# One attention tower on 8 cores: Q and K products between the projections, a gather by rows, M behind the recursion, two low parts by TensorE

## The chip, the cores and the metric

The kernel runs on all 8 cores of one Trainium2 chip, each with 8 of the 64 sequences. Nothing passes between cores. The metric is the device time in microseconds of the slowest core, the median over several runs. Engines are named as in the profile: PE is TensorE, DVE VectorE, ACT ScalarE, POOL GpSimd, SP SyncE.

## The reference

For each sequence (250 tokens of 128 channels) a convolution with signs only, an attention whose scores mix three kinds, and a gated set of experts:

```python
xq, kq = ste_sign(x), ste_sign(kernel)
h = (conv_general_dilated(xq, kq, (1,), 'VALID') + bias - moving_mean) * rsqrt(moving_var + 1e-3) + beta
...
qkv = (layernorm(h) @ w_qkv.T + b_qkv)               # 8 heads of 8
qgr, _ = jnp.linalg.qr(q)
kgr, _ = jnp.linalg.qr(k)
attn_grass = jnp.einsum('bhnd,bhmd->bhnm', qgr, kgr) ** 2 * grassman_scale
dots = jnp.einsum('bhnd,bhmd->bhnm', q, k)
a = jnp.concatenate([dots * scale, dots ** 2 * riem_scale, attn_grass], axis=1)
a = jnp.einsum('oc,bcnm->bonm', conv_w, batchnorm(a)) + conv_b
out = jnp.einsum('bhnm,bhmd->bhnd', softmax(a), v)
h = h + out @ w_proj.T + b_proj
...
h = h + chosen_expert(gelu(layernorm(h) @ W1 + b1))   # softmax gate, the best of 8
```

## The kernel before, in words

Each engine has its own instruction list, written by hand, with a semaphore for every hand-over. There is no planner: the order in the code is the order on the engine. The 8 sequences (248 tokens each behind the convolution) are worked in 4 pairs.

**Front** (`front_tensor`, `front_scalar`, `front_gpsimd`, `front_vector`), pair by pair (p = 0 to 3). DVE takes signs of x (POOL those of p = 2), PE turns them (`turn_x`) and convolves (`conv`), DVE scales to `h_all` and takes mean and variance (`norms`), ACT the root (`deviation`), DVE the inverse, POOL centres and normalises to `z` (`norm`). PE turns `z` (`turn_z`), ACT and DVE split it in a high part `zh` and a low part `zl`. SP restacks both into `zs` by DMA. PE projects to q and k (`project`), ACT keeps them (`qk`, `tops`), PE forms the Gram matrices (`grams`), and DVE masks their 8x8 blocks into `own` (`own_blocks`). `keep_busy` are products whose result nobody reads.

**The recursion.** The QR decompositions are replaced by Gram matrices. PE gathers the blocks of all pairs, one 8x8 block for each of 128 partitions (`gather`, 32 passes), and likewise the top 8 rows of q and k (`gather_tops`). DVE runs `grassmann` on them: a triangular recursion of 7 steps (PIVOTS), a square root by ACT, products and sums into `q8`, a second recursion of 8 steps with signs, and products of the K and Q factors into `mm_`, which it spreads over heads (`spread`, in two halves, L1960). PE turns these into M (`m_products`, L1115). DVE splits M into `mch` and `mcl` and expands both under the mask `bmask` into `mbh` and `mbl` (12 pieces), the weights of the products G1 to G3.

**Prologue of the first pair.** The features of pair 0 are the products Q1 to Q3, K1 to K3, V and G1 to G3 (`feature`, L945 and L946; V is L957), each in a PSUM bank of its own by `FIRST_BANKS`. Exact low parts of `qs`, K1, K2, K3, the expert weights (three thirds), `w1` and `y_bias` are formed by PE as whole minus high part (`rest`, L1075 and L1076), alternating between two banks, and copied out by ACT (`keep_rest`, L1362). Then PE runs 13 filling products (L1067), the M products, 4 more, G1 to G3, and 17 more.

**Slots.** 16 slots for each pair: PE forms scores of 3 tiles with high and low parts (`scores`, L998), DVE the maximum, ACT the exponential, PE turns and multiplies with V. The score tiles `fx` are mixed by ACT and DVE (`mixed`, L1690), their high parts `Fh` copied, their low parts `Fl` formed by POOL (5 of 6 tiles) or DVE (tile 2 of 6). Behind them the epilogue does experts and output.

What sets the order around the change is thus the list of each engine: an instruction that waits holds all behind it on its engine.

Of the kernel before, what the change touches and what calls it, by code (L numbers as in the profile page):

```python
# [31 lines left out]
FT = 3  # L32
# [25 lines left out]
def audio_tower(nc, x, packs, out):  # L58
# [5 lines left out]
    with ExitStack() as ctx:  # L64
# [81 lines left out]
        own = prod[:].rearrange("p i j k -> p (i j k)").rearrange("p (b h j) -> p b h j", b=B, h=H)  # L146
        tops = probT[0:D].rearrange("p a m j n -> p (a m j n)")[:, 0:2 * B * C].rearrange("p (k b c) -> p k b c", k=2, b=B)
        pool_filled = sem("pool_filled")
        tops_ready, own_ready, gathered = sem("tops_ready"), sem("own_ready"), sem("gathered")
        mixing_step = sem("mixing_step")  # L150
        GATHER_BANK, TOPS_BANK, M_BANK, O_BANK = 4, 5, 2, 6
# [22 lines left out]
        with ExitStack() as st:  # L174
            for pack in ("chan", "kconv", "weights", "wf"):
# [21 lines left out]
            qk = sb("qk", [NT, NTILE, 2 * C], stack=st)  # L197
# [15 lines left out]
            ident_ready, kq_ready, sgn_ready, sgn2_ready, qkb_low = (  # L213
                sem("ident_ready"), sem("kq_ready"), sem("sgn_ready"), sem("sgn2_ready"), sem("qkb_low"))
# [12 lines left out]
            HI_WQK, HI_BIAS, HI_Q, HI_KV = range(1, 5)  # L227
            POOL_ZEROS_DONE, POOL_OFFSET_DONE, POOL_WQK_DONE, POOL_Q_DONE, POOL_KV_DONE = 2, 7, 8, 9, 10
# [31 lines left out]
            def front_tensor(pe, product, gather):  # L260
# [6 lines left out]
                def turn_x(p):  # L267

                    if p == 2:
                        pe.wait_ge(sgn2_ready, 1)  # L270
                    else:
                        pe.wait_ge(sgn_ready, min(p + 1, NP - 1))
# [52 lines left out]
                def grams(p):  # L325

                    pe.wait_ge(qk_kept, p + 1)
                    for b in (2 * p, 2 * p + 1):
                        for t in range(2):
                            for k in range(2):  # L330
                                at = slice(k * C, (k + 1) * C)
                                mm = pe.matmul(ps[at, X_BANK + p, (b - 2 * p) * C:(b - 2 * p + 1) * C], qk[:, 2 * b + t, at],
                                               qk[:, 2 * b + t, at], start=t == 0, stop=t == 1)
                    mm.then_inc(gram_ready, 1)

# [9 lines left out]
                turn_x(2)  # L345
                keep_busy(2, 3)
                turn_x(3)
                keep_busy(1, 3)
# [1760 lines left out]
```

## Time and profile before

| what | value |
|---|---|
| median of 3 runs | 324.95 us (323.84 to 325.69) |
| the profiled execution | 324.69 us |
| its span, slowest core (core 3) | 322.9 us |
| spans of the 8 cores | 320.9 to 322.9 us |
| PE busy | 295.3 us (91%) |
| DVE busy | 261.9 us (81%) |
| ACT busy | 220.4 us (68%) |
| POOL busy | 187.9 us (58%) |
| DMA | 5.19 MB in 6517 packets |

Busy shares are means over the whole span. The front and the recursion take the first fifth of it, the slots most of the rest; an engine that is busy 91% over all may wait long in one of them. Spans are counted from the first to the last instruction of a core; the time of an execution is a little more.

### The profile page before, as it was taken

The numbers are of one execution on the slowest core, as the hardware profiler recorded it, in microseconds if no ns is written. First come the engines' busy times: TensorE is split into PE (matmuls) and PEld (weight loads), VectorE is DVE, ScalarE is ACT, GpSimd is POOL, SyncE is SP. The second block draws the span as 40 slices with busy tenths as digits, with TensorE's granted clock in tenths as the row PEclk, the third lists the DMA queues.
The fourth block names the chain that finished last, engine by engine and source line by source line (L and its number), as shares of the span: only waits on it lengthen the run. The fifth ranks groups of instructions, "written<-read, shape, count | busy, mean of one in ns | idle before, by whom it ended". The sixth has DMA issues, their size and how long they took to land.

```text
span 322.9 us, 6795 instructions; the slowest of 8 cores (320.9 to 322.9 us)
## 1 busy us (share of the span) xinstructions
PE 295.3 (91%) x2496; PEld 258.1 (80%) x2496; DVE 261.9 (81%) x604; ACT 220.4 (68%) x448; POOL 187.9 (58%) x227
## 2 busy tenths in 40 slices
PE   7779896988799999999999989999999999899990
PEld 2557563668698998898898889899799999699990
DVE  2555881499998999999999999899999882668885
ACT  3455644476878888787787878778788769838440
POOL 7552000079756588756676785647654753247895
PEclk9999567899999999999999999999999999999997
DMA  7723000000000000000000000000000000000003
GB/s 170 233 66 63 0 1 2 0 2 2 0 0 2 2 0 4 0 2 2 0 2 1 2 0 3 0 3 3 0 2 2 1 2 0 3 0 2 0 4 61
DMA packets 6517, 5.19 MB, mean 16 GB/s; under 512 B 4589, under 2 KB 5973, under 8 KB 6485
## 3 DMA queue, kind: packets, MB, share of 16 engines
q1 hardware_dynamic: 5753, 4.19, 5.1%
q10 hardware_dynamic: 732, 0.58, 0.7%
q8 instruction: 20, 0.33, 0.4%
q14 instruction: 12, 0.10, 0.1%
HBM read 3.24 MB, written 0.51 MB: 12 GB/s over the span
## 4 chain that ended last, share of the span: by engine, by line
PE 57%; DVE 19%; issue 9%; POOL 7%; ACT 5%; DMA 2%; ACTq 0%; DVEq 0%; POOLq 0%
PE ps L998 24%; PE ps L921 6%; PE ps L1013 6%; DVE fx L1690 5%; POOL Fl L1495 4%; PE ps L1028 4%; DVE Fh L1699 4%; PE ps L1075 2%; DVE nmax L1786 2%; DMA xt<-in_x 2%; PE ps L1067 1%; PE ps L918 1%; PE ps L945 1%; PE ps L976 1%; PE ps L946 1%
## 5 line engine op out<-in xcount | busy, mean ns | idle before, releaser
L1495 POOL TENSOR_TENSOR Fl<-fx,Fh 128x496 fp32r<-128x496 f32 x80 | 102.5, 1286 | 63.7 <-DVE Fh L1699 61.6
L998 PE MATMUL ps<-fkh,Fh 128*124 128x248 f32 x384 | 71.1, 294 | 1.2 <-ACT Fh L1358 0.8
L1690 DVE SCALAR_TENSOR_TENSOR fx<-fg,mix,ps 128x496 f32<-128x496 f32 x96 | 68.7, 720 | 0.7 <-ACT ps L1218 0.6
L998 PE MATMUL ps<-fkh,Fl 128*124 128x248 f32 x384 | 65.7, 279 | 3.7 <-POOL Fl L1495 3.4
L1218 ACT ACTIVATE ps<-fq,mix 128x496 f32<-128x496 f32 x96 | 65.4, 683 | 5.0 <-DVE mcl L1970 3.8
L998 PE MATMUL ps<-fkl,Fh 128*124 128x248 f32 x384 | 64.7, 277 | 0.0
L1282 ACT ACTIVATE prob<-ps,nmax 124x248 f32<-124x248 f32 x128 | 52.7, 466 | 12.0 <-DVE nmax L1786 11.8
L998 PEld LDWEIGHTS ps<-fkh,Fl 128*124 128x124 f32 x384 | 53.0, 185 | 5.2 <-POOL Fl L1495 4.8
L998 PEld LDWEIGHTS ps<-fkh,Fh 128*124 128x124 f32 x384 | 53.6, 186 | 3.8 <-ACT Fh L1358 1.2
L1291 ACT COPY probT<-ps 124x496 f32<-124x496 f32 x62 | 35.6, 573 | 29.5 <-PE ps L1013 28.9
L1699 DVE CAST Fh<-fx 128x496 fp32r<-128x496 f32 x90 | 55.6, 618 | 0.0
L998 PEld LDWEIGHTS ps<-fkl,Fh 128*124 128x124 f32 x384 | 52.9, 185 | 0.0
L1786 DVE TENSOR_REDUCE nmax<-ps 124x2 f32<-124x496 f32 x64 | 42.7, 667 | 10.5 <-PE ps L998 10.3
L1013 PE MATMUL ps<-masks,prob 124*124 124x124 f32 x256 | 38.5, 272 | 0.8 <-ACT probT L1291 0.8
L1013 PEld LDWEIGHTS ps<-masks,prob 124*124 124x124 f32 x256 | 28.2, 138 | 7.2 <-issue 6.4
L1028 PE MATMUL ps<-probT,vx 124*9 124x248 f32 x256 | 16.4, 374 | 0.4 <-DVE probT L1668 0.4
L1478 POOL TENSOR_TENSOR fg<-fg 124x256 f32<-124x256 f32 (+2 forms) x16 | 15.3, 956 | 0.6
L921 PE MATMUL ps<-wlh,Fl 128*124 128x264 f32 (+1 forms) x64 | 13.0, 284 | 0.0
L921 PE MATMUL ps<-wll,Fh 128*124 128x264 f32 (+1 forms) x64 | 12.9, 282 | 0.0
L921 PE MATMUL ps<-wlh,Fh 128*124 128x264 f32 (+1 forms) x64 | 12.9, 282 | 0.0
L1568 POOL TENSOR_TENSOR vx<-oT,late 124x256 f32<-124x256 f32 x1 | 0.7, 737 | 20.3 <-DVE mbl L779 20.3
L1633 DVE SCALAR_TENSOR_TENSOR fg<-late,pick,ps 124x512 f32<-124x512 f32 x16 | 12.0, 748 | 0.6
(266 smaller groups left out, 526.1 us busy)
## 6 DMA issues: line engine op xcount, KB each, us to landing
xt<-in_x SPq DMA_DIRECT2D x3, 224.0 KB, 6.1
late<-in_late SPq DMA_DIRECT2D x1, 644.0 KB, 10.3
oT<-in_wall SPq DMA_DIRECT2D x1, 520.0 KB, 10.8
zs<-zh SPq DMA_DIRECT2D x8, 62.0 KB, 2.1
zs<-zl SPq DMA_DIRECT2D x8, 62.0 KB, 2.1
out_dram<-h_all SPq DMA_DIRECT2D x4, 112.0 KB
wf<-in_wf SPq DMA_DIRECT2D x1, 416.0 KB, 8.8
weights<-in_weights SPq DMA_DIRECT2D x1, 256.0 KB, 7.4
```

Source lines behind the costliest of these rows:

```text
L921: mm = pe.matmul(dst, hp[:, g % 2, c, at:at + NT], w_[:, c, lo:hi], start=False, stop=hp is hidh and w_ is wlh and c == 1)
L998: mm = pe.matmul(dst, F_[:, u % 2, o, ft, b * N + t * NT:b * N + (t + 1) * NT], k_[:, par, ft, b * N:(b + 1) * N], start=n == 0, stop=n == ...
L1013: mm = pe.transpose(ps[0:NT, T_BANK, at:at + NT], prob[:, tb, o, mt * NT:(mt + 1) * NT], ident[0:NT, 0:NT])
L1028: mm = pe.matmul(ps[SLOT * j:SLOT * j + VW, O_BANK, b * N:(b + 1) * N], vx[:, par, 2 * b + mt, OG * og + j, :], probT[:, b, mt, j, :], sta ...
L1218: nc.scalar.activation(part(n), fq[:, (par + shift) % 2, ft, :], ACT.Copy, scale=mix[:, 0, ft, head:head + 1]).then_inc(part_ready, 1)
L1282: ins = nc.scalar.activation(prob[:, sp_, o, :], ps[0:NT, score_bank(S), o * N:(o + 1) * N], ACT.Exp, bias=nmax[:, sp_, o:o + 1])
L1291: nc.scalar.copy(probT[:, b, :, j:j + UH, t * NT:(t + 1) * NT], ps[0:NT, T_BANK, 0:2 * UH * NT].rearrange("p (m o n) -> p m o n", m=2, o=U ...
L1478: gp.tensor_tensor(chosen[:, k, 0:m, 0:n], chosen[:, k, 0:m, 0:n], chosen[:, k, 0:m, n:2 * n], ALU.add).then_inc(halved, 1)
L1495: gp.tensor_tensor(Fl[:, u % 2, o, ft, :], fx[:, k % 4], Fh[:, u % 2, o, ft, :].bitcast(F32), ALU.subtract).then_inc(lo_ready[True], 1)
L1690: nv.scalar_tensor_tensor(out=fx[:, k % 4], in0=fg[:, (par + shift) % 2, ft, :], scalar=mix[:, 1, ft, head:head + 1], in1=part(n), op0=ALU ...
L1699: nv.tensor_copy(Fh[:, u % 2, o, ft, :], fx[:, k % 4]).then_inc(hi_ready, 1)
L1786: nv.tensor_reduce(nmax[:, sp_], ps[0:NT, score_bank(S), 0:PW].rearrange("p (o n) -> p o n", o=UH), AX.X, ALU.max, negate=True).then_inc(n ...
```

## The change

- **Front.** POOL no longer takes signs; it places the identity `gw`, and does the products of the mixing factors (`mixing_products`), which stood on DVE. `norm` is parted into `center` and `norm`, `norms` into `features`, `moment_sums` and `mean_variance`, and the parts are interleaved in another order. PE's filling products between projections go, and in their places stand Q1, Q2, Q3, K1, K2 and K3.
- **Gather by rows.** `own` is laid out with the row j outermost, so that the 64 weights of a gather product lie side by side. `tops` and its copies go; `gather_tops` reads `qk` itself, in a new layout, and stands right behind the gather.
- **Rests.** K2's and K3's stand ahead of the experts', in three banks instead of two. ACT copies the high parts of K2 and K3, `w1` and `y_parts` and the rest of `qs` ahead of the square root.
- **The second recursion.** K2's and K3's products are no longer inside it, and the multiply into `tmp` doesn't wait for `signed`.
- **M.** Two sets of products: a wide one, masked by multiplying with 16 columns of the identity, directly readable as the 12 pieces of pair 0; DVE copies and subtracts from PSUM. A narrow one, behind G3, for the other pairs (`mch` by ACT, `mcl` by DVE, expansions by POOL as before). 10 filling products stand ahead of the wide set.
- **Low parts.** Those of tiles 2 and 5 of the first unit are formed by PE (`difference`) and copied by DVE.

```diff
-        own = prod[:].rearrange("p i j k -> p (i j k)").rearrange("p (b h j) -> p b h j", b=B, h=H)
+        own = prod[:].rearrange("p i j k -> p (i j k)").rearrange("p (j b h) -> p j b h", j=D, b=B)
...
                 conv(3)
+                turn_z(1)
                 project(0)
-                turn_z(1)
+                project(1)
                 grams(0)
-                keep_busy(2, 1)
-                project(1)
-                pe.wait_ge(zs_in[0], 64)
-                pe.wait_ge(act_hi, HI_Q)
-                pe.wait_ge(pool_step, POOL_Q_DONE)
-                product(T_Q1)
+                project_q(0, T_Q1)
                 turn_z(2)
+                project_q(1, T_Q2)
                 grams(1)
-                keep_busy(2, 2)
+                project_q(0, T_Q3)
+                turn_z(3)
                 project(2)
-                pe.wait_ge(own_ready, 1)
-                product(T_Q2)
-                turn_z(3)
+                project_q(2, T_K1)
+                project(3)
                 grams(2)
-                keep_busy(3, 3)
-                project(3)
-                product(T_Q3)
+                project_q(0, T_K2)
                 grams(3)
-                keep_busy(2, 3)
+                project_q(3, T_K3)
                 gather()
...
-                                                   own[at].rearrange("p b h j -> p (b h j)")[:, j:B * C:D], dmask[at],
+                                                   own[at, j].rearrange("p b h -> p (b h)"), dmask[at],
...
-                                                   tops[:, half].rearrange("p b c -> p (b c)")[:, j:B * C:D],
+                                                   qk[0:D, 0, half].rearrange("p b c -> p (b c)")[:, j:B * C:D],
...
-                        for d in range(5, D):
-                            pe.wait_ge(b_step, SIGNS_BEGUN + 4 * d)
-                            keep_busy(3)
-                        keep_busy(4)
-                        pe.wait_ge(rest_free, RESTS_TAKEN[R_K3])
-                        m_products()
-                        keep_busy(4)
+                        pe.wait_ge(b_step, SIGNS_BEGUN + 4 * (D - 1))
+                        keep_busy(4, FILL_BANK)
+                        pe.wait_ge(b_step, SIGNED)
+                        keep_busy(6, FILL_BANK)
+                        pe.wait_ge(rest_free, RESTS_TAKEN[R_WALL + 2])
+                        m_products(2 * H, ident[0:BH, 0:2 * H], wide_ready)
                         for k in (T_G1, T_G2, T_G3):
+                            if k == T_G3:
+                                pe.wait_ge(rest_free, RESTS_TAKEN[R_Y])
                             product(k)
-                        keep_busy(8)
-                        for n in range(FT):
-                            pe.wait_ge(mixed_ready, n + 1)
-                            keep_busy(3)
-                        pe.matmul(ps[:, O_BANK, 0:PW], w1l[C:, 0, 0:128], zs[C:, 0], start=True, stop=True)
+                        keep_busy(4, M_BANK)
+                        pe.wait_ge(mixed_ready, 1)
+                        m_products(B, bmask[0:BH, 0:B], m_ready)
+                        pe.wait_ge(mixed_ready, 2)
+                        keep_busy(2, FILL_BANK)
+                        difference(0)
...
+                    def difference(n):
+
+                        k = LOWS_BY_PE[n]
+                        pe.wait_ge(mixed_ready, k + 1)
+                        if n:
+                            pe.wait_ge(lo_ready[False], n)
+                        dst = ps[:, LOW_BANK, 0:PW]
+                        pe.matmul(dst, ident[:], fx[:, k % 4], start=True, stop=False)
+                        pe.wait_ge(hi_ready, k + 1)
+                        pe.matmul(dst, minus[:], Fh[:, 0, k // FT, k % FT, :], start=False, stop=True
+                                  ).then_inc(difference_ready, 1)
...
-                            link(nv.scalar_tensor_tensor(out=signed[:, d:d + 1], in0=pivot, scalar=-0.5, in1=pivot,
-                                                         op0=ALU.is_ge, op1=ALU.add))
+                            beside(nv.scalar_tensor_tensor(out=signed[:, d:d + 1], in0=pivot, scalar=-0.5, in1=pivot,
+                                                           op0=ALU.is_ge, op1=ALU.add))
...
-                        for at, n in ((slice(0, D), D), (slice(D, 12), 12 - D)):
-                            nv.tensor_copy(mch[:, :, at], m_rows[:, :, 0:n]).then_inc(m_split, 1)
...
-                            for piece in pieces(n):
-                                expand_piece(nv, 0, n, *piece).then_inc(piece_ready, 1)
+                            nv.tensor_copy(high_part, wide[:, :, :, sh:sh + D]).then_inc(piece_ready, 1)
+                            dve.wait_ge(piece_ready, 2 * n + 1)
+                            nv.tensor_tensor(low_part[0:C], wide[0:C, :, :, sh:sh + D], high_part[0:C].bitcast(F32),
+                                             ALU.subtract).then_inc(piece_ready, 1)
```

PE ahead of M, before: two rests of K (`kx`), 13 filling products (L1067), the M products (L1115), four more fillings, and the first G product.

```order
L1075 MATMUL ps<-kx,masks 128x496
L1076 MATMUL ps<-fkh,minus 128x496
L1067 MATMUL ps<-zs,whi 128x496 x13
L1115 MATMUL ps<-masks,probT 64x8 x16
L1067 MATMUL ps<-zs,whi 128x496 x4
L951 MATMUL ps<-qs,mbh 128x248
```

PE ahead of M in the changed kernel: the last rests are those of `w1` and the biases, then ten filling products (L1134) and the wide M products (L1193).

```order
L1155 MATMUL ps<-y_parts,minus 65x256
L1154 MATMUL ps<-late,masks 65x264
L1155 MATMUL ps<-y_parts,minus 65x264
L1134 MATMUL ps<-zs,whi 128x496 x10
L1193 MATMUL ps<-masks,probT 64x16 x24
L1012 MATMUL ps<-qs,mbh 128x248
```

The K rests have moved ahead of the experts', three fillings are gone, and M has 24 products of 16 columns instead of 16 of 8.

ACT round the square root (`rs`), before: the root directly behind the high part of K1 (`fkh`), then the table load and the copies.

```order
L1354 CAST fkh<-kx 128x496
L1377 ACTIVATE rs<-gw 128x8
L1379 ACT_TABLE_LOAD
L1379 ACTIVATE exp_table<-masks 128x1
L1362 CAST qs<-ps 64x496
L1382 CAST wlh<-oT 128x1040
```

ACT round the square root in the changed kernel: the rest of `qs` comes from PE's `rest`.

```order
L1432 CAST fkh<-kx 128x496 x3
L1455 CAST w1h<-late 128x256
L1456 CAST y_parts<-late 65x520
L1440 CAST qs<-ps 64x496
L1460 ACTIVATE rs<-gw 128x8
L1462 ACT_TABLE_LOAD
```

Five copies now stand between the high part of K1 and the root: two more high parts, `w1h`, `y_parts` and the rest of `qs`.

## Rows read from the trace of the kernel before

**Rows 1.** Cores: span and mean granted clock of two of them.

```profile
core 3: 322.9 us, clock 0.961
...
core 5: 320.9 us, clock 0.973
```

**Rows 2.** Timeline of PE, cores 3 and 5: start, duration (us), line, shapes, idle before.

```profile
60.07 1.10 PE L1115 MATMUL ps<-masks,probT 64*64 64x8 f32 x32
61.10 1.17 PE L1067 MATMUL ps<-zs,whi 128*128 128x496 f32 x4
...
57.91 1.10 PE L1115 MATMUL ps<-masks,probT 64*64 64x8 f32 x32
```

**Rows 3.** Timeline of DVE, core 3, the recursion.

```profile
31.93 0.22 DVE L1871 COPY gw<-ps 128x64 f32<-128x64 f32 x1 [0.91 <-PE ps L1094]
...
36.71 0.69 DVE L1887 TENSOR_TENSOR prod<-ps,gw 128x512 f32<-128x512 f32 x1 [0.52 <-PE ps L1105]
...
40.17 0.73 DVE L1851 SCALAR_TENSOR_TENSOR kx<-ps,late,oT 128x496 f32<-128x496 f32 x1
40.82 0.15 DVE L1934 SCALAR_TENSOR_TENSOR signed<-q 128x1 f32<-128x1 f32 x1
...
41.12 0.16 DVE L1943 RECIPROCAL inv_pivot<-signed 128x1 f32<-128x1 f32 x1
...
49.07 0.42 DVE L1960 TENSOR_TENSOR probT<-mm_,masks 64x256 f32<-64x256 f32 x1
```

**Rows 4.** Timeline of PE, core 3, from the first projection to the rests.

```profile
16.46 0.35 PE L319 MATMUL ps<-qkb,ones 65*124 65x256 f32 x1 [0.46 <-DVE zl L624]
...
17.49 0.38 PE L304 MATMUL ps<-masks,z 124*128 124x124 f32 x2
18.33 0.69 PE L332 MATMUL ps<-qk 124*64 124x64 f32 x16 [0.46 <-ACT qk L418]
...
20.80 0.39 PE L945 MATMUL ps<-zs,whi 128*128 128x496 f32 x1
...
21.25 0.38 PE L304 MATMUL ps<-masks,z 124*128 124x124 f32 x2
...
29.70 2.09 PE L1094 MATMUL ps<-masks,prod 64*64 64x8 f32 x32
...
40.96 0.41 PE L957 MATMUL ps<-whi,zs 128*124 128x64 f32 x1 [2.00 <-DVE kx L1851]
...
42.63 2.00 PE L1075 MATMUL ps<-kx,masks 128*128 128x496 f32 x2
...
44.85 1.00 PE L1075 MATMUL ps<-oT,masks 128*128 128x348 f32 x2
...
47.39 0.60 PE L1075 MATMUL ps<-late,masks 128*128 128x256 f32 x2
```

**Rows 5.** Timeline of ACT, core 3.

```profile
29.55 0.60 ACT L1344 ACTIVATE fq<-qa 64x496 f32<-64x496 f32 x1
```

**Rows 6.** Windows, cores 3 and 5: busy of PE, PEld, DVE, ACT, POOL, granted clock, DMA.

```profile
45.00:46.00 1.00, 1.00 (x5) 0.66 (x4) 0.86 (x6) 0.57 (x1) 0.00 (x0) 0.82 0.03 8
...
47.00:48.00 1.00, 1.00 (x5) 0.66 (x4) 0.96 (x3) 0.45 (x1) 0.00 (x0) 0.69 0.00 0
```

**Rows 7.** DVE, core 3, behind the recursion, and `own`; page, POOL's low parts.

```profile
61.22 0.32 DVE L1967 CAST mch<-ps 128x64 fp32r<-128x64 f32 x2 [11.73 <-PE ps L1115]
...
61.73 0.29 DVE L779 TENSOR_TENSOR mbh<-mch,masks 128x128 fp32r<-128x128 f32 x1
...
64.25 1.48 DVE L1733 TENSOR_TENSOR fg<-ps,ga 128x496 f32<-128x496 f32 x2
...
68.45 1.79 DVE L1706 TENSOR_TENSOR Fl<-fx,Fh 128x496 fp32r<-128x496 f32 x1
...
19.60 0.28 DVE L630 TENSOR_TENSOR prod<-ps,masks 128x128 f32<-128x128 f32 x1
...
L1495 POOL TENSOR_TENSOR Fl<-fx,Fh 128x496 fp32r<-128x496 f32 x80 | 102.5, 1286 | 63.7 <-DVE Fh L1699 61.6
```

More of the change, by code:

```diff
@@ L633, in own_blocks, with inverses, shift @@
                                      ).then_inc(own_ready, 1)
+                def inverses():
+                    dve.wait_ge(roots_ready, 2)
+                    for tile in (cinv, minv):
+                        nv.reciprocal(tile[:], tile[:]).then_inc(inverse_ready, 1)
+                def shift():
+                    dve.wait_ge(mixing_step, MIXING_DONE)
+                    nv.tensor_reduce(shift_o[:], cw_sb, AX.X, ALU.add).then_inc(shift_ready, 1)
+                    dve.wait_ge(shift_ready, 1)
+                    at = slice(UNIT_ROW, UNIT_ROW + 1)
+                    nv.tensor_copy(mix[at, 0, 1, :], shift_o[at]).then_inc(mix_ready, 1)
                 nv.memset(busy[:], 1.0).then_inc(busy_ready, 1)
@@ L726, in audio_tower, with is_on_pool @@
         ON_POOL = (0, 1, 3, 4, 5)
-        def is_on_pool(k):
-            return k % TILES in ON_POOL
+        LOWS_BY_PE = (2, 5)
+        def is_on_pool(p, k):
+            return k % TILES in ON_POOL and not (p == 0 and k in LOWS_BY_PE)
         def lows(p, k, on_pool):
             share = len(ON_POOL) if on_pool else TILES - len(ON_POOL)
-            return share * (UNITS * p + k // TILES) + sum(is_on_pool(j) == on_pool for j in range(k % TILES + 1))
+            moved = int((p, k) >= (0, LOWS_BY_PE[-1])) * (-1 if on_pool else 1)
+            return moved + share * (UNITS * p + k // TILES) + sum((j in ON_POOL) == on_pool for j in range(k % TILES + 1))
         def pairs(prologue, slot, epilogue):
@@ L1049, in slot @@
                             slot_task(p, par, s, first, last, feature, finish)
+                        if S == 0:
+                            difference(1)
                         if s % 4 == 0:
                             pe.wait_ge(hi_ready, TILES * (UNITS * p + u) + TILES)
+                        if S == 0:
+                            pe.matmul(ps[:, O_BANK, 0:PW], w1l[C:, 0, 0:128], zs[C:, 0], start=True, stop=True)
                         if last and s == NS - 1:
@@ L1073, in rest @@
                         for rows, at, whole, high in parts:
-                            dst = ps[0:rows, REST_BANKS[n % 2], at:at + whole.shape[-1]]
+                            dst = ps[0:rows, REST_BANKS[n % len(REST_BANKS)], at:at + whole.shape[-1]]
                             pe.matmul(dst, ident[0:rows, 0:rows], whole, start=True, stop=False)
@@ L1498, in expand @@
                     def expand(q, third):
+                        if q == 1 and third == 0:
+                            pool.wait_ge(mcl_ready, 1)
                         for n in (2 * third, 2 * third + 1):
@@ L1703, in low @@
                         n, exists, shift, u, o, ft = tile_of(p, k)
-                        if exists and not is_on_pool(k):
+                        if exists and n in LOWS_BY_PE:
+                            dve.wait_ge(difference_ready, LOWS_BY_PE.index(n) + 1)
+                            nv.tensor_copy(Fl[:, u % 2, o, ft, :], ps[:, LOW_BANK, 0:PW]).then_inc(lo_ready[False], 1)
+                        elif exists and not is_on_pool(p, k):
                             dve.wait_ge(hi_ready, n + 1)
@@ L1990, in prologue @@
                             mixed(0, n, 0)
+                        mixed(0, FT + 1, 0)
                         low(0, 2, 0)
-                        for n in range(FT + 1, TILES + 1):
+                        low_compact()
+                        for n in range(FT + 2, TILES + 1):
                             mixed(0, n, 0)
```

307 lines of the change are left out of this document (160 added, 147 removed).

## Prediction

> **What bounds the kernel now.** I first read the spans of the cores beside the one place where they part. Core 3 has a span of 322.9 us and core 5 one of 320.9 [rows 1]. TensorE (PE) starts the products that make M (L1115) at 60.07 us on core 3 and at 57.91 on core 5, each row 1.10 long [rows 2]. Call T the end of that row: 61.2 and 59.0. Span minus T is 261.7 and 261.9. So the program behind T takes 261.7 us wherever T falls, and what moves T moves the end by as much. The change is nearly all in front of T.
>
> Next I read VectorE's (DVE's) timeline up to T. The recursion (`grassmann`) starts at 31.93 with the copy of the gathered blocks and ends at 49.49 with the second half of `spread` [rows 3]. Then DVE stands idle for 11.73 us until the M products end [rows 7]. PE was not ready: its order puts the low parts (L1075), two of which wait for ScalarE (ACT), then 13 filling products, ahead of M. So in this stretch the bound is PE's order and not DVE. Last I read the granted clock. It is 0.82 in the row 45 to 46 us on core 3 and 0.69 in the row 47 to 48 on core 5 [rows 6]: in these rows it came back from half (1.2 GHz) to full (2.4 GHz), after PE had become busy again at about 41 [rows 4].
>
> **Step 1, the front up to the gather: 2.9 us earlier, and the gather 1.0 shorter.** All six Q and K products now lie between projections and Grams, where filling products and waits stood. The first projection starts at 16.46 [rows 4]; it now stands behind the second `turn_z`, whose normalisation waits for `late`, and the sign of x's third part is on DVE instead of GpSimd (POOL). I take these two as cancelling and keep 16.5. From there PE has four projections of 1.03 (16.46 to 17.49), four Grams of 0.6 (0.69 with the tail), six products of 0.45 (20.80 to 21.25) and two turns of 0.22, an estimate from their 0.38 with the tail [rows 4]: 4.1 + 2.4 + 2.7 + 0.4 = 9.6. Three hand-overs like the 0.46 idle in front of that first projection [rows 4] I set at 0.7 in all. The gather then starts at 26.8 where it started at 29.70 [rows 4]. Bounds: no wait at all gives 26.1; the old start, if VectorE's longer queue holds each `zl`, gives 29.7.
>
> The gather's 32 passes take 2.09 us with every 8th element as weights; the M products, with as many passes and columns but contiguous weights, take 1.10 [rows 2, 4]. The gather now reads contiguous weights, so I take 1.1: it ends at 27.9, and DVE copies at 28.0 instead of 31.93 (3.9 earlier). The Trainium skill ("TensorE: Matmul & The Clock Gate", LDWEIGHTS (loading the stationary operand)) says that a weight load costs by its columns alone; by that both layouts would cost the same. The two rows disagree with it by a factor of nearly two, and I go by the rows.
>
> **Step 2, the recursion: 2.2 us shorter.** 17.56 us stand in the rows. Out of it go the K2 and K3 products: the first stands between 40.17 and 40.82 [rows 3], and twice that is 1.3. The wait for the tops goes, 0.52 idle in front of `prod` [rows 3], since they are gathered straight behind the gather (28.0 to 30.1). The multiply into `tmp` no longer waits for `signed`: signed to reciprocal is 0.30 now (40.82 to 41.12 [rows 3]), I take 0.2, seven times 0.1 = 0.7. Against that, ACT must copy the rest of `qs` (0.6, like the row at 29.55 [rows 5]) before the square root, and PE's product for it ends at 32.5: the root comes at 33.1, not 32.3, and 0.3 to 0.4 of it shows, as DVE has `prod` (0.69) to do meanwhile. So 17.56 - 1.3 - 0.5 - 0.7 + 0.3 = 15.4, and `spread` is whole at 43.4 (49.49 before).
>
> **Step 3, PE's way to M: from 11.7 us behind the recursion to 3.6.** Behind the tops (30.1) PE has these low parts, at half clock with the pitch 2.22 us (42.63 to 44.85 [rows 4]) and at full clock half of that. I let the clock fall in the small products of gather and tops, and return at 36.5: cores 3 and 5, busy again from about 41, had it back at about 45.4 and 47.6 [rows 4, 6], and 36.5 behind 30.1 is the later of these two. `qs` to 32.3, V (1.67, 40.96 to 42.63 [rows 4]) to 34.0, K1 to 36.2, K2 to 37.4, K3 to 38.5, three wall thirds of 0.78 (348 of 496 columns of 1.11) to 40.8. The bias rests wait for banks that ACT frees: it keeps K3 at 39.3, makes the second Q tile (two of 0.60 as at 29.55 [rows 5]) to 40.55, keeps the first wall third at 41.0. So PE does the last two rests (1.10 and 0.55, three parts of 0.55, which is 0.60 with the tail at 47.39 [rows 4]) from 41.05 to 42.7. Ten filling products at 0.23 (four are 1.17 with the tail [rows 2]) end at 45.0, and 48 passes of M at 0.034 (1.10 by 32) add 1.65: 46.7. With some ten semaphores on this way I add 0.3: **T = 47.0 against 61.2, 14.2 us earlier.** Here the ten filling products (2.3 us) are on the path, at half clock 4.5.
>
> Bounds for T: at full clock all the way ACT's queue ends the rests at 40.5, the last half of `spread` (43.4) is then late next, and T is 44.6. At half clock all the way, PE's rests end at 48.3, and fills (4.5) and M (3.3) give 56.1.
>
> **Step 4, behind T: nothing.** DVE's four split operations (61.22 to 61.73) go, and twelve expansions from `mch` (61.73 to 64.25) become six pairs of copy and difference from PSUM with a wait inside each: 6 x 0.5 = 3.0 against 0.5 + 2.5 [rows 7]. An operation of the same 128x128 from PSUM (`own`, 0.28) takes as long as one from SBUF (`mbh`, 0.29) [rows 7]. The Trainium skill ("VectorE: DVE Perf Modes", the section on the TRN2 errata) gives PSUM sources 62 cycles more, 65 ns; by it twelve operations would add 0.8 us. The two rows show no such difference, so it stays out of the sum. The second M products (1.65) and the copy of `mch` lie behind the G products, beside DVE's first mixed tiles. The low part of tile 2 cost DVE 1.79 [rows 7] and becomes a copy of 0.6, but it now waits for PE's second products, fills and difference: I find it ready 0.4 before its old time. Tile 5's leaves POOL (1.29 [rows 7]). Bounds: 1 us better, if POOL was the bound of the first units, 2 worse, if slot 0 waits for the second difference.
>
> **Sum.** The profiled execution took 324.7 us (span 322.9 and 1.8 around it). 324.7 - 14.2 = 310.5. The median shown, 324.95, is 0.26 above that execution, so I give **310.8 us**.
>
> **The rivals.**
> 1. The clock does not come back before M. For it: less filling work, and 3.2 us of small products in front of the rests; on core 5 it was low until the row 47 to 48 [rows 6]. Against: on both cores shown the busy stretch brought it back. T is 56.1, 5.1 us earlier: 319.9. The way between (back at 40 to 42) gives 313 to 315.
> 2. ACT and the clock are kind: T is set by `spread` alone, 44.6: 308.4. For it: with the clock full, PE's rests end before the recursion does. Against: it needs that on all eight cores, since the slowest counts.
> 3. The gather by rows saves nothing: 32 passes stay 2.09 us, all behind it is 1.0 later: 311.8. Against it stand the two rows [rows 2, 4]. This is the way it would go by the Trainium skill's rule on weight loads, named in step 1.
> 4. Slower than before. One mechanism: the granted clock stays at half through M and into the first units, because PE there meets only short bursts between waits for the new differences. T is 56.1, and then each microsecond of full-clock matrix work costs one more; PE is busy 91% of the whole span. To be 1.6 us slower than before it must stay low for 6.7 us of such work, some 13 us behind the first score. For it: the 17 filling products behind G become six. Against: the scores follow each other closely, and dense products brought the clock back before [rows 6].
> 5. The change doesn't do what it says: M waits not for the recursion but for the rests, as `rest_free` stands ahead of it. That is in my sum already and costs 3.6, not 11.7.
>
> **Chances.** My path, 310.8 (309 to 313): 0.55. Rival 2: 0.14. Rival 3: 0.08. Between and rival 1: 0.19. Rival 4: 0.03, of which part ends within 0.5%; other mishaps 0.01. The range **307.5 to 316** leaves out half of rival 1 (above) and a better step 4 on top of rival 2 (below). About 0.5% (1.6 us) is what a measurement of this kernel can tell from no change. Faster by more than that: 0.96; the same: 0.02; slower: 0.02.
>
> **What would show it.** In the profile after: the gather at 26 to 28, lasting 1.1 (step 1); 15 to 15.8 us from DVE's copy of the gathered blocks to the end of `spread`, with the tops not waited for (step 2); DVE's wait for the wide products 3 to 5 us, its releaser PE, and ten filling products directly in front (step 3); span minus the end of the wide products still near 261.7 (step 4). I am wrong if that difference grows by more than 2, if DVE still waits 8 us or more for M, or if the gather starts after 29.

## The result, and the profile after

The changed kernel takes **315.34 us** (median of 4 runs, 314.98 to 318.82) where the kernel before took 324.57 beside it (4 runs, 323.84 to 325.69). The ratio is 0.9727, 95% interval 0.9686 to 0.9767: faster, by 9.2 us. I had forecast 310.8 (307.5 to 316.0), so the direction and the wide range hold, the size is 4.5 us off, and the time lies outside the 309 to 313 that I had given 0.55. A second set, in which the changed kernel ran beside the first experiments, gave 314.79 us and 0.9719 (0.9674 to 0.9764). Medians and ratios leave out slow executions, in which cores of a die ran at a lower granted clock (up to 341.9 us).

First the spans of the profiled execution, which took 318.82 us:

```profile
core 0: 311.3 us, clock 0.965
...
core 3: 310.7 us, clock 0.964
core 4: 311.4 us, clock 0.965
core 5: 317.0 us, clock 0.944
```

Seven cores lie at 310.7 to 311.8; core 5 is apart and is told of below. Cores 0 and 3 end 0.6 us apart. By the rule on which the forecast stood, span minus T is constant (261.7, [rows 1, 2]), their T should be 0.6 apart as well. PE's timeline of core 0 (start, length, line, operation, idle before):

```profile
28.40 1.10 PE L1174 MATMUL ps<-masks,prod 64*64 64x8 f32 x32
29.43 2.10 PE L1183 MATMUL ps<-masks,qk 8*64 8x8 f32 x32
...
45.27 2.42 PE L1134 MATMUL ps<-zs,whi 128*128 128x496 f32 x10
47.62 1.57 PE L1193 MATMUL ps<-masks,probT 64*64 64x16 f32 x48
...
55.25 1.57 PE L1193 MATMUL ps<-masks,probT 64*64 64x8 f32 x48 [0.35 <-DVE fx L1775]
56.75 0.72 PE L1134 MATMUL ps<-zs,whi 128*128 128x496 f32 x2
...
58.37 0.51 PE L1059 MATMUL ps<-fkh,Fh 128*124 128x248 f32 x3
```

and that of core 3:

```profile
27.13 0.50 PE L1006 MATMUL ps<-zs,whi 128*128 128x496 f32 x1
27.47 0.39 PE L1007 MATMUL ps<-zs,wlo 128*128 128x496 f32 x1
27.79 1.10 PE L1174 MATMUL ps<-masks,prod 64*64 64x8 f32 x32
...
41.91 2.41 PE L1134 MATMUL ps<-zs,whi 128*128 128x496 f32 x10
44.25 1.57 PE L1193 MATMUL ps<-masks,probT 64*64 64x16 f32 x48
...
51.54 2.73 PE L1193 MATMUL ps<-masks,probT 64*64 64x8 f32 x48
54.20 1.19 PE L1134 MATMUL ps<-zs,whi 128*128 128x496 f32 x2
55.19 1.85 PE L1143 MATMUL ps<-fx,masks 128*128 128x496 f32 x2
56.08 1.38 PE L1145 MATMUL ps<-Fh,minus 128*128 128x496 f32 x1
57.26 0.82 PE L1059 MATMUL ps<-fkh,Fh 128*124 128x248 f32 x3
```

The gather (L1174) takes 1.10 where it took 2.09 [rows 4]. T, the end of the wide products (L1193 with 64x16), is 49.19 on core 0 and 45.82 on core 3: not 0.6 but 3.4 apart. Span minus T is 262.1 and 264.9. DVE's rows tell where core 3 gives its lead back; first core 0:

```profile
29.62 0.23 DVE L1924 COPY gw<-ps 128x64 f32<-128x64 f32 x1 [0.38 <-PE ps L1174]
...
34.77 0.20 DVE L1955 RECIPROCAL rs<-rs 128x8 f32<-128x8 f32 x1 [0.17 <-ACT rs L1460]
...
44.62 0.42 DVE L2012 TENSOR_TENSOR probT<-mm_,masks 64x256 f32<-64x256 f32 x1
49.24 0.29 DVE L2021 CAST mbh<-ps 128x128 fp32r<-128x128 f32 x1 [4.21 <-PE ps L1193]
...
52.14 0.28 DVE L2023 TENSOR_TENSOR mbl<-ps,mbh 64x128 fp32r<-64x128 f32 x1
...
58.57 0.67 DVE L1791 CAST Fl<-ps 128x496 fp32r<-128x496 f32 x1 [0.56 <-PE ps L1145]
```

then core 3:

```profile
43.73 0.42 DVE L2012 TENSOR_TENSOR probT<-mm_,masks 64x256 f32<-64x256 f32 x1
45.88 0.29 DVE L2021 CAST mbh<-ps 128x128 fp32r<-128x128 f32 x1 [1.73 <-PE ps L1193]
...
57.50 0.68 DVE L1791 CAST Fl<-ps 128x496 fp32r<-128x496 f32 x1 [3.27 <-PE ps L1145]
```

DVE's wait for M, 11.73 before [rows 7], is 4.21 on core 0 and 1.73 on core 3. But core 3 then waits 3.27 for the low part of tile 2, the difference that PE now forms; core 0 waits 0.56. These 2.7 us are nearly the whole distance between 262.1 and 264.9. The granted clock (column PEclk, behind the five busy times) says why. Core 0:

```profile
30.00:32.00 2.00, 2.00 (x27) 1.93 (x26) 1.76 (x12) 1.44 (x3) 0.19 (x1) 0.57 0.02 5
...
38.00:40.00 2.00, 2.00 (x4) 1.00 (x3) 1.79 (x13) 0.51 (x2) 0.00 (x0) 0.50 0.00 0
40.00:42.00 2.00, 2.00 (x7) 1.22 (x6) 1.76 (x12) 1.03 (x3) 0.00 (x0) 0.87 0.00 0
...
54.00:56.00 2.00, 1.65 (x30) 1.19 (x28) 1.97 (x4) 0.73 (x2) 0.09 (x1) 0.95 0.00 0
```

Core 3:

```profile
32.00:34.00 2.00, 2.00 (x11) 1.50 (x10) 1.82 (x9) 1.26 (x3) 0.00 (x0) 0.64 0.00 0
34.00:36.00 2.00, 2.00 (x4) 0.98 (x3) 1.83 (x13) 1.96 (x4) 0.00 (x0) 0.51 0.01 4
36.00:38.00 2.00, 2.00 (x8) 1.14 (x7) 1.79 (x13) 1.51 (x4) 0.00 (x0) 1.00 0.00 0
...
54.00:56.00 2.00, 2.00 (x9) 1.33 (x8) 0.23 (x1) 1.68 (x4) 1.47 (x2) 0.50 0.00 0
```

Core 0 is at half clock (1.2 GHz) from about 31 to 40 and has its rests done 3.4 us later; its clock is back at full (2.4 GHz) when the second M products (64x8) run: 1.57 us. Core 3 is back at 36, is early with M, and is at half again from about 50: the same products take 2.73, and the fills and the difference behind them 3.1 (54.20 to the first score at 57.26) where core 0 needs 1.6 (56.75 to 58.37). Over the 16 cores of the two profiles of this kernel span minus T is 262.1 to 262.4 (263.1 and 263.4 on one core each) where the 64x8 products took 1.57, and 264.8 to 265.4 on the nine where they took 2.73. On the two cores between, DVE's wait for the low part is 1.60 and 1.75.

**Core 5.** DVE's row for the convolution's weights waits for their DMA:

```profile
9.49 0.26 DVE L610 TENSOR_SCALAR kq<-kconv 128x192 bf16<-128x192 f32 x1 [3.12 <-DMA kconv<-in_kconv]
```

On the other cores this row starts at 7.8 to 8.4. PE stands idle for 1.95 us, and its clock is at half from about 12 to 25; a part of that:

```profile
16.00:24.00 8.00, 7.75 (x51) 6.87 (x52) 3.71 (x25) 3.44 (x10) 6.13 (x14) 0.50 0.27 60
```

The gather starts at 32.47, 4 us later than elsewhere. This makes the profiled execution 318.82 where the others took 315.0 to 315.6. It came again on core 5 in the profiled execution of experiment 6 (9.39, gather at 32.46).

### The profile page after: what moved, and what is told of

Same layout as the page of the kernel before. It is cut to its first block, busy times and chain, and to the rows that moved or that the text cites. A ratio compares the mean times of both kernels' runs of the same rounds, so it can differ in the third digit from the quotient of the medians.

```text
span 317.0 us, 6873 instructions; the slowest of 8 cores (310.7 to 317.0 us)
## 1 busy us (share of the span) xinstructions
PE 296.4 (93%) x2538; PEld 262.5 (83%) x2538; DVE 259.9 (82%) x597; ACT 219.1 (69%) x445; POOL 185.8 (59%) x231
## 4 chain that ended last, share of the span: by engine, by line
PE 63%; DVE 16%; issue 8%; POOL 7%; ACT 3%; DMA 2%; ACTq 0%; DVEq 0%; POOLq 0%
PE ps L1059 24%; PE ps L982 6%; PE ps L1074 6%; POOL Fl L1578 4%; DVE fx L1775 4%; PE ps L1089 4%; DVE Fh L1784 3%; PE ps L1154 3%; DMA kconv<-in_kconv 2%; DVE nmax L1874 2%; PE ps L1134 2%; PE ps L286 2%; PE ps L1006 1%; PE ps L1012 1%; PE ps L1193 1%
## 5 line engine op out<-in xcount | busy, mean ns | idle before, releaser
L1578 POOL TENSOR_TENSOR Fl<-fx,Fh 128x496 fp32r<-128x496 f32 x79 | 100.8, 1280 | 75.0 <-DVE Fh L1784 65.9
L1599 POOL TENSOR_TENSOR fkl<-kx,fkh 128x496 fp32r<-128x496 f32 x9 | 12.2, 1368 | 0.0
```

Of the source, the lines that this page charges most:

```text
L1578: gp.tensor_tensor(Fl[:, u % 2, o, ft, :], fx[:, k % 4], Fh[:, u % 2, o, ft, :].bitcast(F32), ALU.subtract).then_inc(lo_ready[True], 1)
```

## The experiments

In each, T is the end of the wide M products, and means are over the eight cores of the profile. All but one start from the changed kernel. Experiments 1 to 4, 5 to 8 and 9 to 12 are three sets, each on a chip of its own with the kernel before beside it, so between sets the ratios to that kernel are what can be compared.

**1. The changed kernel again**, as the reference.

> The changed kernel itself, run beside the three edits below so that they have a reference on the same chip. Both theories: 0.965 to 0.977 of the kernel before, median 313.5 to 317. The profile should again show the granted clock at half for 2 to 4 us between 16 and 21 us on most cores (it was so on seven of the eight in the first profile, on none in the kernel before), span minus the end of the wide products at 262.1 to 265.1, and 264 or more only on cores whose clock is at half at the second M products.

314.79 us (6 runs), 0.9719 (0.9674 to 0.9764). Mean gather start 28.03, T 47.6 (45.0 to 49.4), span minus T 264.4, slowest span 314.4. Here the 64x8 products ran at half clock on six cores. Span minus T is above 264 on these six alone, as expected. In the front, however, only one core had the clock fall at 17 us, where I expected most; in the first profile it fell there on five, and on core 5 earlier, not on seven.

**2. Filling products back in the front.**

```diff
-                keep_busy(2, 3)
+                keep_busy(3, 3)
                 conv(2)
+                keep_busy(1, 3)
                 turn_z(0)
                 conv(3)
+                keep_busy(3, 0)
                 turn_z(1)
```

> Theory A (the front is late because the change took out its filling products, and the clock falls in the front): with five more filling products in front of the second turn_z and before conv(2) and turn_z(0), the clock stays at full from 8 to 30 us on nearly all cores, the gather starts at 27.2 to 27.9 instead of 27.8 to 28.8, and the time falls by 0.5 to 1.2 us. A core with a late kconv would no longer lose 4 us. Rival B (the front waits for GpSimd's z and the DMAs, the clock there costs nothing): the clock stays up but the gather starts where it did, 28.2, and the time is the same within 0.5 us, or up to 0.5 longer, as the filling products themselves take 1.1 us.

316.13 us, 0.974 (0.9704 to 0.9776): not faster. The clock stays up in the front on all eight cores and the gather starts 0.5 earlier (27.51). But then on five cores it falls earlier too, in the gather's own small products, and in the mean it is back later (39.2 against 38.2, by 2 us windows); core 1:

```profile
28.00:30.00 2.00, 2.00 (x40) 1.98 (x39) 1.45 (x10) 1.30 (x4) 0.51 (x1) 0.90 0.01 4
30.00:32.00 2.00, 2.00 (x9) 1.03 (x7) 1.75 (x12) 0.44 (x1) 0.00 (x0) 0.50 0.00 0
...
38.00:40.00 2.00, 2.00 (x5) 0.95 (x4) 1.77 (x13) 0.57 (x1) 0.00 (x0) 0.54 0.00 0
```

Mean T is 48.0, later than without the fills (47.6). Each theory was wrong in part: the gather moved, against the rival, and what it gained was lost in the rests, against theory A. The front was not where the time lay.

**3. No filling products ahead of M.**

```diff
-                        pe.wait_ge(b_step, SIGNS_BEGUN + 4 * (D - 1))
-                        keep_busy(4, FILL_BANK)
-                        pe.wait_ge(b_step, SIGNED)
-                        keep_busy(6, FILL_BANK)
```

> The ten filling products in front of the wide M products are gone, with their waits for the sign recursion. Theory A (they lie on the path): the wide products start 2.0 to 2.4 us earlier, right behind the last rest or behind the end of spread, and the time falls by 2 us on all cores. Rival C (they pay for themselves by the clock): the wide products start earlier, but the clock falls to half before or in them and the stage behind runs at half for longer, span minus the end of the wide products grows from 262 to 265 to 265 to 268, and the time is the same or up to 2 us longer.

313.88 us, 0.9663 (0.9631 to 0.9695), 0.9 below the changed kernel of experiment 1; the intervals still overlap. Mean T is 45.8, 1.8 earlier. On core 2 PE waits for DVE's `spread` and no longer the other way round:

```profile
43.69 0.64 PE L1193 MATMUL ps<-masks,probT 64*64 64x16 f32 x16
44.64 1.11 PE L1193 MATMUL ps<-masks,probT 64*64 64x16 f32 x32 [0.32 <-DVE probT L2008]
```

Span minus T stays about as it was (264.1 in the mean), with the 64x8 products at 2.73 on four cores. So the fills cost on the path, and they had not kept the clock for what follows: the rival is out. Of the 1.8 us the slowest of eight cores, which is what is timed, shows half.

**4. The low part of tile 2 on DVE again.**

```diff
-        LOWS_BY_PE = (2, 5)
+        LOWS_BY_PE = (5,)
...
-                            difference(1)
+                            difference(0)
...
-                        difference(0)
```

> The low part of tile 2 is again a difference on VectorE instead of two products on TensorE and a copy; the second M products and the fills stay. Theory A (the chain on TensorE behind G3 sets the first scores: fills, 48 passes, fills, difference): without its last link span minus the end of the wide products falls by 0.5 to 1 us on cores at full clock and by 2 to 3 us on those at half clock, and the time falls by 0.5 to 2 us. Rival D (VectorE is the bound there, so the move to TensorE was worth its price): VectorE's subtraction takes 0.7 to 1.8 us where the copy takes 0.67, and the time is the same or up to 1 us longer.

314.1 us, 0.9671 (0.9638 to 0.9704). T is unchanged (47.5). Span minus T is 261.7 to 262.4 on the five cores with the 64x8 products at 1.57, and 263.1 to 263.8 on the three with 2.73. DVE's subtraction on core 3, one of these three:

```profile
55.62 0.73 DVE L1774 SCALAR_TENSOR_TENSOR fx<-fg,mix,ps 128x496 f32<-128x496 f32 x1
56.27 1.00 DVE L1793 TENSOR_TENSOR Fl<-fx,Fh 128x496 fp32r<-128x496 f32 x1
```

It waits for nothing and takes 1.00, where the copy took 0.67 behind a wait of 0.56 or 3.27. By the spans theory A has the direction, though both prices are below its own: giving this low part to PE costs 0.2 to 0.3 us at full clock and some 1.4 at half. The time is 0.7 lower, which this measurement alone does not set apart.

**5. The filling products behind M instead of ahead of it.** Experiment 3, and five fills in the gap in which PE waits for the first low piece:

```diff
                         m_products(2 * H, ident[0:BH, 0:2 * H], wide_ready)
+                        keep_busy(5, FILL_BANK)
```

> No filling products in front of the wide M products, five behind them, in the 1.2 us in which TensorE waits for the first low piece of M. In the runs so far span minus the end of the wide products had two values: 262.1 to 262.4 where the clock was back at full for the second M products (1.57 us), 264.8 to 265.4 where it was at half (2.73). Theory C' (the idle and the small products between the wide M products and G3 let the clock fall, and fills there keep it): the second M products take 1.57 on nearly all cores, span minus the end of the wide products is 262 to 262.5 on nearly all, their end is at 45 to 47, the slowest span 308.5 to 310 and the time 310.5 to 312, 1.5 to 3 us below the 313.9 of the kernel without these fills. Rival (the clock falls from what PE did earlier, whatever follows): it falls at the same place, half of the cores stay at 265, and the time is that of the kernel without the fills, 313.5 to 314.5, or 0.3 more.

312.1 us, 0.9605 (0.9561 to 0.9648): below the changed kernel, with intervals apart. Core 1:

```profile
44.60 1.11 PE L1193 MATMUL ps<-masks,probT 64*64 64x16 f32 x32 [0.40 <-DVE probT L2009]
45.63 1.41 PE L1134 MATMUL ps<-zs,whi 128*128 128x496 f32 x5
...
51.27 1.57 PE L1193 MATMUL ps<-masks,probT 64*64 64x8 f32 x48 [0.63 <-DVE fx L1772]
```

The 64x8 products take 1.57 on all eight cores; no 2.73 is left, and span minus T is 261.9 to 263.6. Not all of it is back at 262: on six cores the clock is at half for some 3.4 us in the first scores. The rival, that the clock falls whatever PE does there, is out, and not by this one profile alone: with five fills behind M (experiments 5, 6, 11 and 12) the 64x8 products took 2.73 on one core of 32 (1.76 on another), and in the eight profiles of this kernel and its edits without them 2.73 on 28 of 64.

**6. Both edits, 5 and 4.**

```diff
-        LOWS_BY_PE = (2, 5)
+        LOWS_BY_PE = (5,)
...
-                        keep_busy(4, FILL_BANK)
...
-                        keep_busy(6, FILL_BANK)
...
+                        keep_busy(5, FILL_BANK)
...
-                        difference(0)
```

> The same, and the low part of tile 2 again as a difference on VectorE. On its own this edit made span minus the end of the wide products 261.7 to 262.4 at full clock (0.3 less) and 263.1 to 263.8 at half (1.4 less). Theory A: it adds to the other edit where cores are at half clock; 0.3 to 1 us below fills_behind_m, 310 to 311.5. Rival D (VectorE is the bound behind): the same as fills_behind_m within 0.3 us.

310.86 us (6 runs, 310.6 to 314.66), 0.9577 (0.9526 to 0.9628), the lowest of all, by the ratios 1.4% below the changed kernel. That it equals my forecast is chance: it is another kernel. The execution of 314.66 is the profiled one, with core 5 late. Mean span minus T is 262.3, against 262.9 in experiment 5, as theory A has it. The last 1.2 us of the time against experiment 5 lie within the two intervals.

**7. The gather with strided weights.** The blocks are laid out as before the change, all else stays.

```diff
-        own = prod[:].rearrange("p i j k -> p (i j k)").rearrange("p (j b h) -> p j b h", j=D, b=B)
+        own = prod[:].rearrange("p i j k -> p (i j k)").rearrange("p (b h j) -> p j b h", b=B, h=H)
...
-                                                   own[at, j].rearrange("p b h -> p (b h)"), dmask[at],
+                                                   prod[at].rearrange("p i j k -> p (i j k)")[:, j:B * C:D], dmask[at],
```

> The changed kernel with the old layout of the own blocks, so that the gather's weights are again every 8th element; the passes and columns are the same. Theory (the layout sets the time of a pass): the 32 passes take 2.09 us instead of 1.10, VectorE's copy and all behind it comes 1.0 later, the time rises by 0.5 to 1.2 us over the changed kernel, 315.5 to 316. Rival (a weight load costs by its columns alone, and the passes got faster by something else, as what stood in front of them): the 32 passes stay at 1.10 and the time is unchanged.

```profile
28.76 2.09 PE L1174 MATMUL ps<-masks,prod 64*64 64x8 f32 x32
```

2.09 again, on every core, against 1.10. The layout alone does it. 316.18 us, 0.9727 (0.9674 to 0.9779): the microsecond is certain on the row, and too small for this timing. It doesn't simply add to the end, either: mean T is 49.6, 2.0 later than in experiment 1, the 64x8 products take 1.57 on all eight cores, and mean span minus T is 263.2 instead of 264.4. Where T falls and where the clock falls behind it hang together.

**8. The kernel before without its 13 filling products** and their waits, nothing else.

```diff
-                        for d in range(5, D):
-                            pe.wait_ge(b_step, SIGNS_BEGUN + 4 * d)
-                            keep_busy(3)
-                        keep_busy(4)
                         pe.wait_ge(rest_free, RESTS_TAKEN[R_K3])
                         m_products()
```

> The kernel before, without its 13 filling products in front of the M products and their waits; K products, rests and the recursion stay where they are. It shows how much of the gain came from the wait for M alone. If the fills were the last thing on the way to M: M starts at 55.7 to 56.3 instead of 60.1 (held then by ScalarE's copy of the last K rest) and the time falls by 3 to 4.5 us, to 320.5 to 321.5. If the clock then stays at half through M and G: M ends 1 us later than that, and what follows takes up to 3 us longer: 322 to 324.5.

322.6 us, 0.9928 (0.9892 to 0.9965): small, but clear of no change. Core 3, the core of [rows 2]:

```profile
53.75 1.38 PE L1076 MATMUL ps<-fkh,minus 128*128 128x496 f32 x1
55.78 1.88 PE L1115 MATMUL ps<-masks,probT 64*64 64x8 f32 x32 [0.66 <-ACT fkl L1358]
57.59 2.02 PE L1067 MATMUL ps<-zs,whi 128*128 128x496 f32 x4
```

M starts at 55.78, as expected, and ends at 57.66 instead of 61.17. It takes 1.88 instead of 1.10, at a lower clock: of the two branches it is the second, 322 to 324.5. Span minus T is 262.3 on this core, and the time is 2.4 us lower. The rest of the wait is K2's and K3's rests, which stand last and wait for ACT. Taking the fills away without moving those rests brings a quarter of what the change brought.

**9. `signed` as a link again.**

```diff
-                            beside(nv.scalar_tensor_tensor(out=signed[:, d:d + 1], in0=pivot, scalar=-0.5, in1=pivot,
+                            link(nv.scalar_tensor_tensor(out=signed[:, d:d + 1], in0=pivot, scalar=-0.5, in1=pivot,
```

> The changed kernel with one link back: the multiply into tmp again waits for signed. The forecast set this at 7 times 0.1 = 0.7 us. Theory (the recursion is DVE's path to M): copy of the gathered blocks to the end of spread takes 15.7 to 15.8 us instead of 15.05 to 15.2, and on cores where the clock is back early (wide products right behind spread) M is as much later; on cores where the rests at half clock set M, nothing changes; the time rises by 0 to 0.7 us, 315 to 316. Rival (the in-order engine gives each of these gaps anyway): the recursion stays at 15.1.

From the copy of the gathered blocks to the end of `spread` it is now 15.84 to 16.11 us, where the changed kernel had 15.14 to 15.43: 0.70, seven times 0.10. Core 1:

```profile
29.07 0.22 DVE L1924 COPY gw<-ps 128x64 f32<-128x64 f32 x1 [0.38 <-PE ps L1174]
...
44.49 0.42 DVE L2012 TENSOR_TENSOR probT<-mm_,masks 64x256 f32<-64x256 f32 x1
```

The rival is out. The time, 315.96 us and 0.9683 (0.963 to 0.9737), tells nothing: behind `spread`, PE was not ready in the mean anyway.

**10. DVE's K2 and K3 multiplies inside the recursion** (behind its first copy).

```diff
                 own_blocks(2)
-                product(T_K2)
                 own_blocks(3)
-                product(T_K3)
...
+                        first_product(T_K2)
+                        first_product(T_K3)
                         for d in range(D - 1):
```

> The changed kernel with VectorE's multiplies of the K2 and K3 products behind its copy of the gathered blocks, not beside own_blocks in the front; TensorE's order stays. The forecast took 1.3 us for the two. Theory: copy to the end of spread takes 16.4 to 16.5 us instead of 15.1; the gather starts 0 to 0.1 us earlier, as own_blocks(3) no longer stands behind the K2 multiply; TensorE's rest of qs waits for bank 2 until 31, no longer than now; the time rises by 0.5 to 1.3 us where the recursion sets M and by nothing where the rests set it: 315 to 316.5. Rival (the multiplies hold own_blocks(3) back in the front, so they cost there what they save here): the gather starts 0.4 to 0.7 us earlier and the time is unchanged.

The recursion takes 16.62 to 16.64 on all cores, 1.2 to 1.5 more, and the gather is no earlier (28.4): in the front the two multiplies are free, and the rival is out. 315.85 us (three executions, 315.52 to 318.56), 0.9727 (0.9647 to 0.9807): the time does not tell it from the changed kernel.

**11. The first projection ahead of the second turn**, on top of experiment 6.

```diff
-                turn_z(1)
                 project(0)
+                turn_z(1)
                 project(1)
```

> fills_behind_m_low2 with the first projection back in front of the second turn_z, as in the kernel before. The forecast took the move of turn_z and the earlier sign on VectorE as cancelling. Theory E (TensorE waits 1.2 us for GpSimd's z in front of turn_z(1), and the projection could stand in that gap): the first projection starts at 15.8 to 16.3 instead of 16.1 to 16.6, the gather 0.3 to 1 us earlier, at 27.2 to 27.6, and the clock does not fall at 17 to 19 us on any core; time 309.8 to 310.8 against 310.9. Rival (the second projection then waits for the later turn, or for ACT's split of it): the idle moves to the front of project(1), the gather starts at 28.0 to 28.5 and the time is 310.9 to 311.9.

312.19 us, 0.9584 (0.9534 to 0.9635), the same as experiment 6 by the interval. Core 2:

```profile
15.90 0.36 PE L317 MATMUL ps<-qkb,ones 65*124 65x256 f32 x1 [0.95 <-DVE zl L655]
...
18.22 0.38 PE L317 MATMUL ps<-qkb,ones 65*124 65x256 f32 x1 [0.91 <-DVE zl L655]
```

The first projection starts earlier and the second waits 0.91 for its low part. The mean gather start is 28.5, and 28.3 without the one core at 30.45, whose clock was at half from about 18 to 25. The rival holds: the place of the second turn does not matter, as the forecast had it.

**12. Experiment 6 without the six fills behind G3.**

```diff
-                        keep_busy(4, M_BANK)
                         pe.wait_ge(mixed_ready, 1)
                         m_products(B, bmask[0:BH, 0:B], m_ready)
-                        pe.wait_ge(mixed_ready, 2)
-                        keep_busy(2, FILL_BANK)
```

> fills_behind_m_low2 without the four filling products behind G3 and the two behind the second M products. Theory (they are beside VectorE's mixed tiles and only keep the clock): the second M products start where they did, as they wait for the first mixed tile, span minus the end of the wide products stays at 261.5 to 262.5, or the clock is at half in the first scores on more cores and it rises to 263 to 264; time 310.9 to 312.5. Rival (they are on the way to the first scores): the first score starts 0.5 to 1 us earlier, span minus the end of the wide products is 261 to 261.5 and the time 310 to 310.6.

312.81 us, 0.9588 (0.9546 to 0.9631). Mean span minus T rises from 262.3 to 263.0. In experiment 6 the first scores already meet the half clock on all eight cores, for some 3.4 us on seven of them; here it is twice as long on seven, and on one core the 64x8 products fall under it as well (2.73). By span minus T the fills pay for themselves; the time cannot show it.

## Why the prediction was right, and where not

**What bounds the kernel: right for T, wrong for what lies behind.** DVE's wait for M was PE's order, and went from 11.73 to 1.73 and 4.21. But "what moves T moves the end by as much" failed. In the kernel before it held on all cores (261.6 to 261.9). In the changed one PE has fills, 48 passes, fills and a difference between G3 and the first score, DVE waits for that difference, and the stage is 2.8 us longer where the chain runs at half clock.

**Step 1: the layout right, the start mis-sized.** The gather took 1.10, as forecast, and experiment 7 shows the cause. The Trainium skill ("TensorE: Matmul & The Clock Gate", LDWEIGHTS (loading the stationary operand)) has a weight load cost by its columns alone; here the same columns took 2.09 and 1.10, so the rows were the ones to follow. The gather started at 28.0 in the mean of experiment 1 and at 28.3 in the first profile (without core 5), not at 26.8. The first projection was on time (16.0 to 17.2 on 15 of 16 cores, 16.5 forecast). The mis-sized term is the six products at 0.45: they took 0.44 to 0.66 each (0.66 on core 3, 27.13 to 27.79), on every one of these cores 3.5 us in all instead of 2.7. The four projections took 4.4 instead of 4.1 where the clock stayed up. Seven of those nine cores then idled 0.43 to 1.29 us in front of Q1 for the DMA of `zs`. On the six where the clock had fallen the projections took 5.4 to 5.7, and that wait was gone.

**Step 2: right.** Forecast 15.4, measured 15.14 to 15.43. Three of its terms hold one by one: `signed` 0.70 (forecast 0.7), the K products 1.2 to 1.5 (1.3), and the root behind the rest of `qs` (0.3). The last was not tested alone, but the rows show it: on the nine cores where the recursion takes 15.40 to 15.43 DVE's reciprocal of `rs` waits 0.16 to 0.18 for ACT's root (34.77 on core 0), on the others (15.14 to 15.16) it doesn't wait.

**Step 3: T = 47.0 was a good mean and a poor maximum.** Over the two profiles T was 45.0 to 49.7, 47.9 in the mean, without core 5. The step that failed is "I let the clock return at 36.5": on these 15 cores it was back between 35 and 41, at 40 or later on six of them, and the slowest of eight counts. The fills cost 2.35 (2.3 forecast), and experiment 3 shows them on the path. M took 1.57 (1.65).

**Step 4: wrong.** Behind T I had "nothing", and it came out at +0.4 to +0.7 where the 64x8 products ran at full clock (+1.4 and +1.7 on one core each) and +3.1 to +3.7 at half; the bound of +2 was too low. The step that failed is tile 2's low part, which I had found ready 0.4 before its old time, with no level of the clock named. In the kernel before it was whole 9.07 behind T (70.24 [rows 7], T at 61.17 [rows 2]), in the changed one 10.05 on core 0 and 12.36 on core 3. The first score came 8.05 behind T before (core 3),

```profile
69.22 0.60 PE L998 MATMUL ps<-fkh,Fh 128*124 128x248 f32 x3
```

and 9.18 (core 0) and 11.44 (core 3) in the changed kernel. The six pairs of pieces were right: 3.2 us (3.0 forecast) from 49.24 to 52.42 on core 0, and 0.27 to 0.29 for each operation from PSUM. The Trainium skill's 62 cycles for PSUM sources ("VectorE: DVE Perf Modes", TRN2 errata), named in that step, do not show in these rows either.

**The sum.** For the slowest core I had 308.7 (322.9 less 14.2). In experiment 1's profile that core has T = 49.42, 2.4 later, and 265.0 behind it, 3.3 more: 314.4.

**The rivals.** What came is near the way that rival 1 names as between (313 to 315), with more than half of the price in another place: behind T. That the time fell into the range is thus owed to its width and not to my path. Rival 4's mechanism, half clock into the first unit, is real and was given 0.03; it costs 2.8 us, far less than a loss would need. Rival 3 fell by the gather's 1.10, and experiment 7 shows the layout as its cause. Rival 2 asked for a clock that is back early on all eight cores, which neither profile of the changed kernel shows. The sign I had given, span minus T larger by more than 2, is the one that came, on nine of 16 cores.

**Open.** Which instruction tips the clock on one core and not on another; why the second M products met full clock on all cores of experiment 7; why `kconv` lands late on single cores; and what keeps the clock down in the first scores of experiment 5.

## What to carry to other kernels

A constant distance from a marker to the end holds only as long as the stage behind the marker keeps its work: when a change puts a chain on PE there, price the chain at both clock levels. Filling products belong where the engine waits (here behind M, 5 of them, in a gap of 1.2 us) and not on the way to what others wait for (10 of them, 2.35 us). When the slowest of eight cores is timed, forecast the late end of a core-to-core spread, not its middle.

## What the runs showed of the hardware

- The granted clock fell in rows where PE was busy all the time: 0.57 in 30 to 32 on core 0, 2.00 us busy of 2.00, with 64x8 and 8x8 products. On cores 0 and 3 it came back while the products of the rests ran (windows 40 to 42 and 36 to 38). With the clock kept up in the front (experiment 2) it fell sooner, in 28 to 30 on five of eight cores, where none fell in experiment 1.
- Two cores running the same list ended 0.6 us apart with T 3.4 apart: the one whose clock came back early was at half again in the next stage.
- Five products in a gap of 1.2 us: the 48 small passes some 4 us later took 1.57 us on 30 of 32 cores, and without the five on 36 of 64.
- 32 passes of 64 weights took 1.10 us with the weights side by side and 2.09 with every 8th element.
- The row that waits for `kconv`'s DMA started 1.1 to 1.7 us late on one core, and the gather 4 us late: PE's idle 1.95 us were followed by 13 us at half clock.
